# A compressed interaction network on eight cores: six gathers and a pause until strip 0, group 0 picked gather by gather, group 2 copied within SBUF, four ScalarE strips in subs 0 to 2

## The chip, the cores and the metric

The kernel runs on all 8 cores of one Trainium2 chip (two dies, cores 0 to 3 and 4 to 7). Each core takes 64 of the 512 samples and computes its part alone. The metric is the device time of the slowest core, in microseconds; lower is better.

## The reference

```python
e = jnp.stack([tbl_0[ids[:, 0]], ..., tbl_38[ids[:, 38]]], axis=1)   # 512 x 39 x 16
x0 = inputs
xk = inputs
outs = []
for W in filters:            # f0, f1, f2: (fields of x0 * fields of xk) x 128
    b, f, d = x0.shape
    g = xk.shape[1]
    z = jnp.einsum('bfd,bgd->bfgd', x0, xk).reshape(b, f * g, d)
    cur = jnp.einsum('bpd,pm->bmd', z, W)
    outs.append(cur)
    xk = cur
result = jnp.concatenate(outs, axis=1)
return jnp.sum(result, axis=-1)
...
h = jnp.concatenate([z, dense_ctx], axis=1)
h = jnp.maximum(h @ W_top1 + b_top1, 0.0)
h = jnp.maximum(h @ W_top2 + b_top2, 0.0)
y = h @ W_top3
```

Everything is float32. The weights f1 and f2 hold 39 x 128 x 128 numbers each.

## The kernel before

The 64 samples of a core form eight *subs* of 8 samples (128 columns: 8 samples by 16 dimensions), and the subs form five *groups*: groups 0 and 1 have one sub, groups 2, 3 and 4 two each. For each group the rows of the tables are gathered by indirect DMAs that GpSimd (POOL) issues (`found<-in_tables,rows`, 3 gathers for groups 0 and 1, 5 for the others, 21 in all). Before the change, 13 of them go ahead of everything else on POOL and the others stand between its additions.

**Layer 0** needs, for a group, x0 with its fields repeated three times (`thrice`) and seven tiles of x0 with its fields shifted (`shifted`). In groups 0 and 1 these come from TensorE: VectorE spreads the found rows (`spread`), TensorE picks x0 out of them (L809), ScalarE and VectorE split x0 into a high and a low half (`x_parts`, L663 and L535), TensorE selects thrice (L816) and the tiles (L829) with a matrix of ones and zeros into PSUM. In groups 2 to 4 the found rows go to a scratch tensor in DRAM (L404) and are read back as x0, thrice and shifted (L413, L415, L423). VectorE multiplies shifted and thrice (`products0`, L554) in four turns (two in group 1), and TensorE multiplies the products by w0 into the one PSUM bank `acc0` (`layer0`, L840). `turn_x0_t` (L795) transposes x0; `keep_x0_t` brings it to SBUF.

**Layer 1** is done in *strips*. Strip q belongs to sub q // 10 and covers four of the 39 fields: TensorE makes 128 x 512 numbers in one of seven PSUM banks. In subs 0 and 1 that are two passes of one float32 matmul (L866), from sub 2 on three matmuls of high and low halves (L880, L881, L884), for which the weights w1 are split piece by piece (five pieces): the high half on ScalarE (L656), the low half on VectorE (L518) or POOL (L466). Each strip is then multiplied by x0, field by field, either by ScalarE (`BY_ACT`, L711, whose results POOL adds up, L474) or by VectorE, which adds at once (L587, four instructions a strip). A sub is closed by three additions of POOL (L481, L484, L487), the next diagonal (L381), and a matmul (L897) ahead of strip 9 of the next sub. Layer 2 and the top network follow after strip 79.

**The order.** Every engine runs its own list in order, written by a loop over q. In it stand, at fixed q, the preparation of the next groups: the tables `SPLIT_AT`, `PICK_AT`, `THRICE_AT`, `TILES_AT`, `PRODUCTS_AT`, `X0_T_AT`, `LAYER0_AT` and `PLANS` say at which strip the halves of x0, the picks, the selections, the products and the matmuls of layer 0 of a group are issued, each ahead of strip q's own instruction on that engine. `GATHERS_IN` says behind which addition (u, k) of POOL a gather stands. SyncE (SP) issues the other loads in order: w1 in five pieces once group 0's gathers have landed, then per group the writes and reads, then w2 and the rest. ScalarE's queue loads w0 in two parts and the selection matrix. Twenty-one matmuls keep TensorE busy (`keep_warm`, L937) until the first pick.

## Time and profile before

| | |
|---|---|
| time, median of 3 runs | 124.88 us (123.07 to 125.28) |
| the profiled execution's own time | 123.32 us |
| its span, slowest core (core 7) | 121.5 us |
| spans of the eight cores | 112.2 to 121.5 us |
| PE / DVE / ACT / POOL busy, core 7 | 107.0 / 76.1 / 58.0 / 80.6 us |
| w1, five pieces, SP | four of 512 KB, one of 448 KB |
| gathers, POOL | 21, 21.3 us |
| HBM read | 10.75 MB |

PE is TensorE, DVE VectorE, ACT ScalarE. A busy time is the sum over an engine's instructions; an average over the whole span hides that the stages have different limits, so the rows below are cut by stage. Times in timelines count from the start of the span of the core named. Each engine's idle time before a group of instructions stands in brackets with what ended it. The granted clock is the share of full speed (2.4 GHz) that TensorE had.

### The profile page before, as it was taken

Reading aid. Unit: us, or ns where it says so; the run is one execution under the profiler, and the core shown is the slowest. Engines: PE = TensorE matmul, PEld = TensorE weight load, DVE = VectorE, ACT = ScalarE, POOL = GpSimd, SP = SyncE. Lnnn points to the kernel's source line nnn. Section 1 sums busy time; section 2 is a strip of 40 time slices with the busy share of each in tenths; the row PEclk is TensorE's granted clock in tenths of the full one; section 3 lists DMA queues with packets and bytes.
Section 4 is the critical chain, followed back from the end, with each engine's and each line's share of the span. In section 5 each row is a group of like instructions: output and inputs, shape, how many; then the busy total and the mean of one; then the engine's idle time right before and its main releaser. Section 6 shows DMA issues by size and latency. Waiting matters only on the chain.

```text
span 121.5 us, 1888 instructions; the slowest of 8 cores (112.2 to 121.5 us)
## 1 busy us (share of the span) xinstructions
PE 107.0 (88%) x578; PEld 79.0 (65%) x578; DVE 76.1 (63%) x206; ACT 58.0 (48%) x192; POOL 80.6 (66%) x78
## 2 busy tenths in 40 slices
PE   3982954999999996897599999989999999999992
PEld 2761733645474463585388888677888888887991
DVE  3005211726878999959949775968957895991010
ACT  0500130136976960678135468964658667712021
POOL 1877771000489999999999999999757959930000
PEclk9999555569999999999959999999999999999999
DMA  0671799217200022700000023799893000000000
GB/s 7 144 221 8 247 262 343 30 47 204 78 3 8 8 21 74 252 6 3 3 0 11 3 21 60 236 302 309 274 337 111 3 0 0 0 0 5 0 0 0
DMA packets 10067, 11.05 MB, mean 91 GB/s; under 512 B 4754, under 2 KB 8655, under 8 KB 9930
## 3 DMA queue, kind: packets, MB, share of 16 engines
q1 hardware_dynamic: 8982, 9.76, 27.0%
q10 hardware_dynamic: 404, 1.02, 2.9%
q0 software_dynamic: 672, 0.17, 1.4%
q8 instruction: 4, 0.07, 0.2%
q14 instruction: 5, 0.04, 0.1%
HBM read 10.75 MB, written 0.19 MB: 90 GB/s over the span
## 4 chain that ended last, share of the span: by engine, by line
PE 56%; DVE 15%; DMA 13%; another core or an unknown queue 5%; issue 5%; SPq 3%; ACTq 1%; ACT 0%; DVEq 0%
PE strip L866 9%; PE strip L884 8%; PE strip L880 8%; PE strip L881 8%; DVE z L554 7%; PE acc L840 6%; DMA w_mirror<-in_w_lower 5%; DVE scaled L587 5%; PE acc L913 4%; DMA shifted<-x_fields 4%; PE strip L897 3%; DMA found<-in_tables,rows 2%; DMA x_fields<-found 1%; DMA ids_sb<-in_ids 1%
## 5 line engine op out<-in xcount | busy, mean ns | idle before, releaser
L474 POOL TENSOR_TENSOR added<-added,product 128x512 f32<-128x512 f32 x22 | 30.0, 1365 | 18.4 <-ACT product L711 17.4
L587 DVE SCALAR_TENSOR_TENSOR scaled<-strip,x_t,scaled 128x128 f32<-128x128 f32 x128 | 35.4, 343 | 7.2 <-PE strip L884 4.9
L711 ACT ACTIVATE product<-strip,x_t 128x128 f32<-128x128 f32 x88 | 25.2, 372 | 16.8 <-PE strip L884 11.3
L880 PE MATMUL strip<-w_hi,x_hi 128*128 128x512 f32 (+1 forms) x60 | 27.4, 456 | 0.0
L458 POOL DMA_INDIRECT found<-in_tables,rows x21 | 21.3, 1015 | 4.8 <-issue 3.7
L884 PE MATMUL strip<-w_hi,x_lo 128*128 128x512 f32 (+1 forms) x60 | 23.9, 399 | 0.0
L881 PE MATMUL strip<-w_lo,x_hi 128*128 128x512 f32 (+1 forms) x60 | 23.8, 396 | 0.0
L840 PE MATMUL acc<-z,w 117*128 117x256 f32 (+1 forms) x70 | 17.6, 381 | 5.0 <-issue 3.2
L840 PEld LDWEIGHTS acc<-z,w 117*128 117x128 f32 x70 | 13.1, 220 | 10.9 <-DVE z L554 4.8
L866 PE MATMUL strip<-w_raw,x_first 128*128 128x512 f32 (+1 forms) x40 | 20.1, 626 | 0.0
L554 DVE TENSOR_TENSOR z<-shifted,thrice 117x512 f32<-117x512 f32 (+1 forms) x12 | 14.2, 1187 | 1.0 <-issue 1.0
L587 DVE SCALAR_TENSOR_TENSOR scaled<-strip,x_t,first 128x128 f32<-128x128 f32 x32 | 9.0, 344 | 7.7 <-PE strip L884 5.4
L881 PEld LDWEIGHTS strip<-w_lo,x_hi 128*128 128x128 f32 x60 | 11.6, 193 | 2.8 <-issue 0.2
L880 PEld LDWEIGHTS strip<-w_hi,x_hi 128*128 128x128 f32 x60 | 11.6, 193 | 2.6 <-issue 0.2
L884 PEld LDWEIGHTS strip<-w_hi,x_lo 128*128 128x128 f32 x60 | 11.6, 193 | 2.5
L711 ACT ACTIVATE first<-strip,x_t 128x128 f32<-128x128 f32 x32 | 9.2, 368 | 7.3 <-PE strip L884 4.0
L711 ACT ACTIVATE added<-strip,x_t 128x128 f32<-128x128 f32 x32 | 9.2, 373 | 5.2 <-PE strip L884 4.4
L866 PEld LDWEIGHTS strip<-w_raw,x_first 128*128 128x128 f32 x40 | 7.5, 203 | 5.9 <-issue 5.1
L937 PE MATMUL strip<-x_parts 103*128 103x512 f32 x24 | 8.9, 518 | 2.0 <-DVE x_parts L606 2.0
L481 POOL TENSOR_TENSOR added<-added,scaled 128x512 f32<-128x512 f32 x7 | 9.4, 1338 | 0.4
L937 PEld LDWEIGHTS strip<-x_parts 103*128 103x128 f32 x24 | 6.0, 254 | 3.4 <-DVE x_parts L606 2.0
L554 DVE TENSOR_TENSOR z<-strip,thrice 117x256 f32<-117x256 f32 (+1 forms) x4 | 1.6, 392 | 7.9 <-remote 6.8
(80 smaller groups left out, 104.4 us busy)
## 6 DMA issues: line engine op xcount, KB each, us to landing
w<-in_L_rec_f SPq DMA_DIRECT2D x1, 2496.0 KB, 13.0
shifted<-x_fields SPq DMA_DIRECT2D x9, 273.0 KB
w_raw<-in_L_rec_f SPq DMA_DIRECT2D x4, 512.0 KB
wt<-in_W_top SPq DMA_DIRECT2D x1, 768.0 KB, 14.7
wt<-in_W_top SPq DMA_DIRECT2D x1, 512.0 KB, 15.4
w_raw<-in_L_rec_f SPq DMA_DIRECT2D x1, 448.0 KB
w<-in_w_upper ACTq DMA_DIRECT2D x1, 409.5 KB
w_mirror<-in_w_lower ACTq DMA_DIRECT2D x1, 409.5 KB
```

The source lines that it names most:

```text
L458: pool.indirect_dma_start(out=found[:, n, :], out_offset=None, in_=a["tables"][:, :], in_offset=bass.IndirectOffsetOnAxis(ap=rows[:, n:n + ...
L474: pool.tensor_tensor(added[:, u % 2, :, :], added[:, u % 2, :, :], product[:, product_number(u, k) % PRODUCTS, :, :], ALU.add).then_inc(ad ...
L481: pool.tensor_tensor(added[:, u % 2, :, :], added[:, u % 2, :, :], scaled[:, u % 2, :, :], ALU.add).then_inc(add_step, 1)
L554: dve.tensor_tensor(z0[:, m % Z_SLOTS, 0:count * size].rearrange("p (t n) -> p t n", t=count), tiles_in, thrice[:, columns_of(g)].rearrang ...
L587: dve.scalar_tensor_tensor(into, strip[:, slot_of_strip(q) % Y_BANKS, j, :], x0_t[:, u, f:f + 1], onto, ALU.mult, ALU.add).then_inc(scale_ ...
L711: last = act.activation(into[:, j, :], strip[:, slot_of_strip(q) % Y_BANKS, j, :], ACT.Copy, scale=x0_t[:, u, f:f + 1])
L840: last = pe.matmul(acc0[:, 0:size], w0[:, t, :], z0[:, m % Z_SLOTS, size * k:size * k + size], start=(t == 0), stop=(t == T0 - 1))
L866: pe.matmul(into, x1_first[:, columns], w1_raw[:, of, :].rearrange("p f m -> p (f m)"), start=True, stop=True).then_inc(strip_ready, 1)
L880: pe.matmul(into, x1_hi[:, columns], hi, start=True, stop=False)
L881: pe.matmul(into, x1_hi[:, columns], lo, start=False, stop=False)
L884: pe.matmul(into, x1_lo[:, columns], hi, start=False, stop=True).then_inc(strip_ready, 1)
L937: pe.matmul(strip_flat[:, 0, :], x0_parts[:, N - P:N], x0_parts[:, N - BANK:N], start=True, stop=True)
```

## The change

- The gathers that go first are six (groups 0 and 1) and not 13. POOL then adds the two parts of w0 (before: VectorE), waits for strip 0, and only then issues group 2's five gathers. The ten others stand behind additions, at new places; group 4's last now stands in sub 3.
- SP loads the first piece of w1 when group 0's gathers have landed, the others when group 1's have. ScalarE's queue loads the selection matrix first, and the second part of w0 only when the matrix is there.
- Group 0: each gather has its own semaphore; VectorE spreads and TensorE picks gather by gather; thrice is picked straight from the spread rows (`pick_thrice`, with a repeated picking matrix that ScalarE makes) and not selected from x0's halves.
- Group 2 leaves the scratch tensor: SP copies its five gathers within SBUF to x0 (`move`), and TensorE selects thrice and the tiles as in groups 0 and 1. All its tiles pass through the bank acc0, one turn at a time.
- In subs 0 to 2 ScalarE has four strips of ten (0, 3, 5, 8), not five; VectorE six. The first piece of w1 is split at strips 1 and 3, inside the strip loop. z0 has four slots, not three; one warm-up matmul goes.
- The places of each group's preparation stand in one table by group, at absolute strips.

```diff
+GATHERED_IN = [[1] * GATHERS[0], [GATHERS[1]], [1] * GATHERS[2]] + [[count - 1, 1] for count in GATHERS[3:]]
 PICKED = 2
+SELECTED = 3
...
-Z_SLOTS = 3
+Z_SLOTS = 4
...
-BY_ACT = ((0, 2, 4, 6, 8),) * (SUBS - 2) + ((0, 3, 5, 8), (0, 2, 4, 6))
+BY_ACT = ((0, 3, 5, 8),) * 3 + ((0, 2, 4, 6, 8),) * (SUBS - 5) + ((0, 3, 5, 8), (0, 2, 4, 6))
-HIGH_W1_AT = {3: 1, 6: 2, 11: 3, 14: 4}
-LOW_W1_AT = {9: 1, 15: 2}
+HIGH_W1_AT = {1: 0, 4: 1, 7: 2, 11: 3, 14: 4}
+LOW_W1_AT = {3: 0, 9: 1, 15: 2}
...
-WARM_UP = 21
+WARM_UP = 20
...
-SPLIT_AT = (None, None, 10, 26, 46)
-PICK_AT = 2
-X0_LOW_AT = 3
-THRICE_AT = 4
-TILES_AT = (4, 6)
-PRODUCTS_AT = (5, 7)
-X0_T_AT = 8
-LAYER0_AT = 9
-GATHERS_AHEAD = FIRST_GATHER[3] + 2
-GATHERS_IN = {(0, 0): 1, (0, 1): 1, (0, 2): 1, (1, 0): 1, (1, 1): 1, (1, 2): 1, (2, 0): 1, (2, 2): 1}
+W0_FIRST = 4
+GATHERS_AHEAD = FIRST_GATHER[2]
+GATHERS_BEHIND = FIRST_GATHER[3]
+GATHERS_IN = {(0, 0): 2, (0, 1): 2, (1, 0): 1, (1, 1): 1, (2, 0): 1, (2, 1): 1, (3, 0): 1, (3, 1): 1}
...
-    (STRIPS, 4): Plan(3, [2, 3, 5, 7], [6, 7, 8, 9], 9),
-    (2 * STRIPS, 4): Plan(8, [8, 10, 12, 14], [11, 13, 15, 17], 18),
+    1: Plan(split=2, thrice=4, tiles=(4, 6), products=(5, 7), x0_t=8, kept=8, layer0=(9, 9), x1=9),
+    2: Plan(split=11, thrice=12, tiles=(13, 14, 15, 16), products=(14, 15, 16, 17), x0_t=12, kept=12,
+            layer0=(18, 18, 19, 19), x1=19),
+    3: Plan(split=28, tiles=(), thrice=None, x0_t=29, kept=30, products=(34, 35, 36, 37), layer0=(36, 37, 38, 39), x1=39),
+    4: Plan(split=48, tiles=(), thrice=None, x0_t=49, kept=50, products=(51, 52, 54, 55), layer0=(53, 54, 56, 57), x1=58),
...
+            def move(g):
+                for k in range(GATHERS[g]):
+                    sp.wait_ge(gathered[g][k], 16)
+                    begin, end = AT_ONCE[g] * k, min(AT_ONCE[g] * k + AT_ONCE[g], FIELDS)
+                    sp.dma_start(x0[begin:end, columns_of(g)].rearrange("f (b d) -> f b d", d=D),
+                                 found[0:(end - begin) * GROUP_B[g], FIRST_GATHER[g] + k, :]).then_inc(x0_in[g], 16)
...
-            sp.wait_ge(gathered[0], 16 * GATHERS[0])
-            for i in range(W1_PIECES):
+            wait_gathered(sp, 0)
+            load_w1(0)
+            wait_gathered(sp, 1)
+            for i in range(1, W1_PIECES):
                 load_w1(i)
-            for g in range(PICKED, GROUPS):
+            for g in range(PICKED, SELECTED):
+                move(g)
+            for g in range(SELECTED, GROUPS):
                 write(g)
...
+            pool.wait_ge(w0_in, 32)
+            for tiles in (slice(0, W0_FIRST), slice(W0_FIRST, T0)):
+                pool.tensor_tensor(w0[:, tiles, :], w0[:, tiles, :], w0_mirror[:, tiles, :], ALU.add).then_inc(w0_ready, 1)
+            pool.wait_ge(strip_ready, 1)
+            for n in range(GATHERS_AHEAD, GATHERS_BEHIND):
+                gather(n)
             pool.wait_ge(mask_in, 16)
-            later = GATHERS_AHEAD
+            later = GATHERS_BEHIND
...
-            def spread_found(g):
+            def spread_found(g, part):
+                begin, count = sum(GATHERED_IN[g][:part]), GATHERED_IN[g][part]
                 dve.wait_ge(mask_in, 16)
-                dve.wait_ge(gathered[g], 16 * GATHERS[g])
-                at_least(dve, x0_picked, g)
-                shape = [P, GATHERS[g], SUB_B, D]
-                dve.tensor_tensor(spread[:],
-                                  found[:, FIRST_GATHER[g]:FIRST_GATHER[g + 1], :].rearrange("p k (o d) -> p k o d", o=1).to_broadcast(shape),
+                dve.wait_ge(gathered[g][part], 16 * count)
+                at_least(dve, thrice_turned, g)
+                shape = [P, count, SUB_B, D]
+                dve.tensor_tensor(spread[:, begin:begin + count, :, :],
+                                  found[:, FIRST_GATHER[g] + begin:FIRST_GATHER[g] + begin + count, :]
+                                  .rearrange("p k (o d) -> p k o d", o=1).to_broadcast(shape),
                                   mask[:].rearrange("p (k b d) -> p k b d", k=1, d=1).to_broadcast(shape),
                                   ALU.mult).then_inc(spread_ready, 1)
...
-                if g < PICKED:
+                if g < SELECTED:
                     dve.wait_ge(thrice_ready, g + 1)
...
-            dve.wait_ge(w0_in, 32)
-            dve.tensor_tensor(w0[:], w0[:], w0_mirror[:], ALU.add).then_inc(w0_ready, 1)
             dve.wait_ge(select_in, 16)
             dve.tensor_copy(select[:], select_raw[0:PART_ROWS, :]).then_inc(select_ready, 1)
-            spread_found(0)
+            for part in range(GATHERS[0]):
+                spread_found(0, part)
             low_x0(0)
             for i in range(TURNS[0]):
                 products0(0, i)
-            low_w1(0)
...
-                if q == 1:
-                    spread_found(1)
-                if q == X0_LOW_AT:
-                    low_x0(1)
-                if q in PRODUCTS_AT:
-                    products0(1, PRODUCTS_AT.index(q))
-                if q == STRIPS:
-                    sum_x1(1)
-                if q in SPLIT_AT:
-                    low_x0(SPLIT_AT.index(q))
-                if g is not None:
-                    if n in plan.products:
-                        products0(g, plan.products.index(n))
-                    if n == plan.x1:
-                        low_x1(g)
+                if q == SPREAD_AT:
+                    spread_found(1, 0)
+                for g, plan in PLANS.items():
+                    if q == plan.split + (g < PICKED):
+                        low_x0(g)
+                    if q in plan.products:
+                        products0(g, plan.products.index(q))
+                    if q == plan.x1:
+                        if g >= PICKED:
...
+            act.dma_start(select_raw[:], a["select"]).then_inc(select_in, 16)
             act.dma_start(w0[:], a["w0_upper"]).then_inc(w0_in, 16)
+            act.wait_ge(select_in, 16)
             act.dma_start(w0_mirror[:], a["w0_lower"]).then_inc(w0_in, 16)
-            act.dma_start(select_raw[:], a["select"]).then_inc(select_in, 16)
 
             act.wait_ge(parts_set, 1)
             act.copy(y[:], x0_parts[0:1, N - OWN:N].bitcast(F32))
+            act.wait_ge(pick_in, 16)
+            act.copy(pick_thrice_of[:],
+                     pick[:].rearrange("p k (f o) -> p k f o", o=1).to_broadcast([P, GATHERS[0], FIELDS, PER_TILE])
+                     ).then_inc(pick_thrice_ready, 1)
...
+                of_gathers = range(GATHERS[g])
+                for k in of_gathers:
+                    if g == 0:
+                        pe.wait_ge(spread_ready, k + 1)
...
+            def pick_thrice():
+                pe.wait_ge(pick_thrice_ready, 1)
+                for k in range(GATHERS[0]):
+                    last = pe.matmul(thrice_bank[0][0:ROWS, :],
+                                     pick_thrice_of[:, k, :, :].rearrange("p f j -> p (f j)"),
+                                     spread[:, k, :, :].rearrange("p b d -> p (b d)"),
+                                     start=(k == 0), stop=(k == GATHERS[0] - 1))
+                last.then_inc(thrice_turned, 1)
...
+                if g >= PICKED and i == 0:
+                    pe.wait_ge(thrice_ready, g + 1)
+                    pe.wait_ge(x0_t_ready, g + 1)
...
+                if i == 0 and PICKED <= g < SELECTED:
+                    pe.wait_ge(z0_ready, TURNS_BEFORE[g + 1])
...
             keep_warm(WARM_UP)
             pick_x0(0)
+            pick_thrice()
             keep_warm(WARM_PARTS)
             pe.wait_ge(select_ready, 1)
-            select_thrice(0)
+            pe.wait_ge(x0_hi_ready, 1)
+            pe.wait_ge(x0_lo_ready, 1)
             for i in range(TURNS[0]):
                 select_tiles(0, i)
             keep_warm(WARM_PRODUCTS)
-            pe.wait_ge(w0_ready, 1)
             for i in range(TURNS[0]):
+                pe.wait_ge(w0_ready, 1 if tiles_of(0, i)[-1] < W0_FIRST else 2)
```

What the tables do to VectorE's list in sub 0, from its first strip (L587 or L609 `first`) to the first product of group 1. Before:

```order
L587 SCALAR_TENSOR_TENSOR scaled<-strip,x_t,first 128x128 [waits strip_ready,product_step,x0_t_ready]
L587 SCALAR_TENSOR_TENSOR scaled<-strip,x_t,first 128x128 x3
L535 TENSOR_TENSOR x_parts<-acc,x_parts 39x128 [waits x0_hi_ready]
L587 SCALAR_TENSOR_TENSOR scaled<-strip,x_t,scaled 128x128 [waits scale_step,strip_ready]
L587 SCALAR_TENSOR_TENSOR scaled<-strip,x_t,scaled 128x128 [waits scale_step] x3
L554 TENSOR_TENSOR z<-acc,thrice 117x384 [waits l0_step,shifted_turned,thrice_ready]
```

The same stretch in the change:

```order
L609 SCALAR_TENSOR_TENSOR scaled<-strip,x_t,first 128x128 [waits strip_ready,product_step,x0_t_ready]
L609 SCALAR_TENSOR_TENSOR scaled<-strip,x_t,first 128x128 x3
L609 SCALAR_TENSOR_TENSOR scaled<-strip,x_t,scaled 128x128 [waits scale_step,strip_ready]
L609 SCALAR_TENSOR_TENSOR scaled<-strip,x_t,scaled 128x128 [waits scale_step] x3
L538 TENSOR_TENSOR w_lo<-w_raw,w_hi 128x1024 [waits w1_hi_ready]
L557 TENSOR_TENSOR x_parts<-acc,x_parts 39x128 [waits x0_hi_ready]
L609 SCALAR_TENSOR_TENSOR scaled<-strip,x_t,scaled 128x128 [waits scale_step,strip_ready]
L609 SCALAR_TENSOR_TENSOR scaled<-strip,x_t,scaled 128x128 [waits scale_step] x3
L576 TENSOR_TENSOR z<-acc,thrice 117x384 [waits l0_step,shifted_turned,thrice_ready]
```

The low half of group 1's x0 (`x_parts`) has moved behind strip 2 and the split of w1's first piece, and the first product (`z`) behind strip 4.

VectorE's list in sub 1 of the change, from strip 12 to the last product of group 2 (before, the products read `shifted` in SBUF, and only the first of them waited for anything but layer 0):

```order
L576 TENSOR_TENSOR z<-acc,thrice 117x512 [waits l0_step,shifted_turned,thrice_ready]
L609 SCALAR_TENSOR_TENSOR scaled<-strip,x_t,scaled 128x128 [waits scale_step,strip_ready]
L609 SCALAR_TENSOR_TENSOR scaled<-strip,x_t,scaled 128x128 [waits scale_step] x3
L538 TENSOR_TENSOR w_lo<-w_raw,w_hi 128x1024 [waits w1_hi_ready]
L576 TENSOR_TENSOR z<-acc,thrice 117x512 [waits l0_step,shifted_turned,thrice_ready] x2
L609 SCALAR_TENSOR_TENSOR scaled<-strip,x_t,scaled 128x128 [waits scale_step,strip_ready]
```

And TensorE's list there, from the selection in front of strip 12 to the one in front of strip 16:

```order
L848 MATMUL acc<-x_parts,select_sb 128x256 [waits out0_ready,x0_lo_ready,x0_hi_ready]
L810 MATMUL acc<-select_sb,x_parts 128x40 x2
L905 MATMUL strip<-w_raw,x_first 128x512 [waits w1_in_1,x1_first_ready,product_step]
L865 MATMUL acc<-x_parts,select_sb 128x256 [waits x0_t_ready,thrice_ready]
L865 MATMUL acc<-x_parts,select_sb 128x256
L905 MATMUL strip<-w_raw,x_first 128x512 [waits w1_in_1,x1_first_ready,scale_step]
L865 MATMUL acc<-x_parts,select_sb 128x256 [waits z0_ready]
L865 MATMUL acc<-x_parts,select_sb 128x256
L905 MATMUL strip<-w_raw,x_first 128x512 [waits w1_in_2,x1_first_ready,scale_step]
L865 MATMUL acc<-x_parts,select_sb 128x256 [waits z0_ready]
L865 MATMUL acc<-x_parts,select_sb 128x256
```

Each later selection (L865) waits for `z0_ready`, the product of the turn before; before the change no such matmul stood between these strips.

## Rows read from the trace of the kernel before

**Rows 1.** Cores: span and mean granted TensorE clock.

```profile
core 0: 112.2 us, clock 1.000
...
core 3: 116.4 us, clock 0.955
...
core 7: 121.5 us, clock 0.930
```

**Rows 2.** Timeline, VectorE, core 7: start, us, instruction, [idle before <-releaser].

```profile
17.62 0.42 DVE L554 TENSOR_TENSOR z<-strip,thrice 117x256 f32<-117x256 f32 x1 [3.16 <-remote]
```

**Rows 3.** Stages, core 7: stretch, us, busy PE PEld DVE ACT POOL, clock, DMA share, GB/s.

```profile
9.00:12.00 3.00, 0.52 (x5) 0.55 (x6) 1.81 (x3) 0.00 (x0) 2.25 (x3) 1.00 0.12 9
12.00:16.00 4.00, 3.74 (x17) 3.10 (x16) 0.71 (x2) 0.90 (x3) 3.19 (x4) 0.56 0.79 249
```

**Rows 4.** Stages, core 0, ahead of its first pick.

```profile
9.00:12.00 3.00, 1.94 (x11) 1.06 (x9) 1.71 (x4) 0.26 (x1) 2.39 (x3) 1.00 0.35 64
```

**Rows 5.** Timeline, TensorE, core 7: strips 0 and 1.

```profile
23.62 3.21 PE L866 MATMUL strip<-w_raw,x_first 128*128 128x512 f32 x4
```

**Rows 6.** Stages, core 0: strips 0 to 9, strips 10 to 19.

```profile
15.85:28.00 12.15, 12.15 (x49) 6.77 (x50) 8.98 (x24) 8.45 (x27) 7.39 (x7) 1.00 0.49 123
28.00:42.00 14.00, 12.44 (x39) 6.64 (x39) 12.65 (x27) 8.04 (x26) 13.47 (x11) 1.00 0.47 125
```

**Rows 7.** Timeline, TensorE, core 0, in strips 0 to 8.

```profile
15.85 1.95 PE L866 MATMUL strip<-w_raw,x_first 128*128 128x512 f32 x4 [0.17 <-issue]
...
19.93 0.62 PE L816 MATMUL acc<-x_parts,select_sb 103*128 103x128 f32 x1
...
20.73 1.93 PE L866 MATMUL strip<-w_raw,x_first 128*128 128x512 f32 x4
22.56 0.66 PE L829 MATMUL acc<-x_parts,select_sb 103*128 103x128 f32 x4
...
24.47 0.54 PE L795 MATMUL acc<-select_sb,x_parts 103*128 103x40 f32 x1
```

**Rows 8.** Timeline, VectorE, core 0.

```profile
18.29 1.13 DVE L587 SCALAR_TENSOR_TENSOR scaled<-strip,x_t,first 128x128 f32<-128x128 f32 x4 [1.14 <-ACT first L711]
19.45 0.28 DVE L535 TENSOR_TENSOR x_parts<-acc,x_parts 39x128 fp32r<-39x128 f32 x1
...
23.74 0.68 DVE L554 TENSOR_TENSOR z<-acc,thrice 117x512 f32<-117x512 f32 x1
...
35.17 1.21 DVE L518 TENSOR_TENSOR w_lo<-w_raw,w_hi 128x1024 fp32r<-128x1024 f32 x1
36.30 1.75 DVE L554 TENSOR_TENSOR z<-shifted,thrice 117x512 f32<-117x512 f32 x1
```

**Rows 9.** Timeline, ScalarE, core 0.

```profile
22.85 1.06 ACT L656 CAST w_hi<-w_raw 128x1024 fp32r<-128x1024 f32 x1
24.17 1.14 ACT L711 ACTIVATE product<-strip,x_t 128x128 f32<-128x128 f32 x4 [0.26 <-PE strip L866]
...
27.73 0.40 ACT L663 CAST x_parts<-x 39x256 fp32r<-39x256 f32 x1
```

**Rows 10.** Chain that ended last, core 7: start, us, what.

```profile
75.13 4.46 DMA shifted<-x_fields
...
81.34 0.99 DVE z L554
```

**Rows 11.** Timeline, POOL, core 7.

```profile
66.74 1.23 POOL L458 DMA_INDIRECT found<-in_tables,rows  x1
68.00 1.28 POOL L481 TENSOR_TENSOR added<-added,scaled 128x512 f32<-128x512 f32 x1
...
71.35 4.17 POOL L474 TENSOR_TENSOR added<-added,product 128x512 f32<-128x512 f32 x3
```

**Rows 12.** Stages, core 7, behind a gap in TensorE's work.

```profile
57.00:59.00 2.00, 0.08 (x2) 0.04 (x1) 1.97 (x2) 0.61 (x3) 1.91 (x3) 1.00 0.05 4
...
61.00:64.00 3.00, 3.00 (x10) 2.50 (x9) 1.66 (x4) 1.14 (x6) 2.84 (x4) 0.55 0.00 0
```

107 lines of the change are left out of this document (53 added, 54 removed).

## The prediction

> **What bounds the kernel now.** I read the cores first. The profiled execution took 123.32 us on a slowest core of 121.5 us, but core 0 did the same program in 112.2 and core 3 in 116.4 [rows 1]. So the time is a maximum over eight cores that differ by 9 us, and the question is where they part. The VectorE timeline of core 7 shows it: before strip 0 the four products of group 0 stand apart, one of them after 3.16 us of idleness that the profile can only call "remote" [rows 2]. The stage table gives the second cause: from 9 to 12 us TensorE is busy 0.52 us on core 7 and 1.94 us on core 0, and afterwards core 7 runs at a granted clock of 0.56 in 12 to 16 us, between the two levels of 1.2 and 2.4 GHz, where core 0 still has the full clock [rows 3, 4]. Strip 0 starts at 23.62 us on core 7 and at 15.85 on core 0 [rows 5, 7]; that is 7.8 of the 9.3 us between the two spans. Everything behind strip 0 takes nearly the same time on both: 121.5 - 23.62 = 97.9 and 112.2 - 15.85 = 96.4 us.
>
> Behind strip 0 I use core 0, whose clock never falls. In strips 0 to 9 (12.15 us) TensorE is busy all the time. In strips 10 to 19 (14.0 us) TensorE is busy 12.44 and VectorE 12.65 [rows 6]: both are close to full, and the products of group 2 stop TensorE for about 1.6 us. That is the stretch on which the change works.
>
> **The change, part by part.** *Ahead of strip 0.* Spreading gather by gather takes two thirds of the spread, and the addition of w0, off VectorE's way to the first pick. The new selection of thrice costs TensorE something like the four small matmuls of group 1 (0.80 us from 19.93 to 20.73 [rows 7]) behind that pick, and the selection of the tiles now waits for it. I take 0.6 us of gain on a core without trouble. POOL adds w0 behind its six gathers, 1.26 us each [rows 11]; that is while VectorE still spreads and TensorE selects, and the first half of w0 should be there for the first product. Bounds: nothing, and 1.6 us. The larger part is the disturbance. The weight load now sends one piece of five until the gathers of group 1 have landed, and POOL issues seven gathers fewer while the products of group 0 run. TensorE has also more to do in 9 to 12 us. No row shows what makes the "remote" waits, so I bound the slowest core: all disturbances gone, 112.2 - 0.6 = 111.6; the clock loss of core 3 stays, 116.4 - 0.6 = 115.8; nothing changes, 121.5 - 0.6 = 120.9. I take the middle of the first two and 1 us for the worst of eight: 114.7, or **-6.8 us**.
>
> *Strips 0 to 9.* The change gives VectorE strip 2 and the low half of the first weight piece, both ahead of the low half of group 1's x0, which TensorE awaits in front of strip 4. VectorE's first strip starts 18.29 - 15.85 = 2.4 us after strip 0; then come 1.13 for that strip, 1.13 for strip 2, 1.21 for the split and 0.28 for the low half [rows 8]: 6.2 us. Before, TensorE went on at 19.93, that is 4.1 [rows 7]: **+2.2** with the wake-up. Next, TensorE wants product 0 of group 1. It used to stand ahead of VectorE's strip of that moment; now it stands behind strip 4, which TensorE makes only after the selection: 0.80 + 0.9 + 1.13 + about 0.7 = 3.5 us, where it was 22.56 - 19.93 = 2.6: **+0.9**. The same for product 1 behind strip 6: 0.5 + 0.9 + 1.13 + 0.68 = 3.2 where it was 24.47 - 22.56 = 1.9: **+1.2** [rows 7, 8]. TensorE was full here, so nothing hides these: +4.3 us.
>
> *Strips 10 to 19.* Group 2's products now read PSUM (0.68 us for 512 columns) and not SBUF (1.75) [rows 8], which saves VectorE about 3 us, and it gets one strip more (1.13). But all seven tiles pass through the one bank of acc0, so each selection waits for the product before it, and TensorE cannot run ahead. The waits, one after the other:
> - In front of strip 12: strip 10 (0.9), ScalarE's strip (1.14), its high weight half (1.06), its high half of x0 (0.40), VectorE's low half (the same shape, so 0.4), wake-ups 0.3 [rows 9]. That is 4.2; two strips cover 1.8. Wait 2.4.
> - In front of strip 14: VectorE's strip 12 and product 0, 1.13 + 0.68, against 1.1 of tiles and strip 13. Wait 0.7.
> - In front of strip 15: strip 14, the weight split and product 1, 1.13 + 1.21 + 0.68. Nothing else for TensorE. Wait 3.1.
> - In front of strip 18: strip 16 and product 3, 1.7 with the wake-up, against strip 17. Wait 0.8.
> Sum 7.0. The new selections are eight matmuls of 256 columns; at four small ones in 0.80 [rows 7] I take 1.2. The old waits of 1.6 go. **+6.6 us**. The copies of group 2 within SBUF cost nothing: five gathers behind strip 0 end 6 us after it, and ScalarE wants the data some 19 us after it; without that cover each would cost what a write to the scratch tensor costs. The adds that POOL loses were not waited for either.
>
> *Strips 20 on.* What is late next is group 4's last gather. It moves from behind sub 2's last add to behind sub 3's second. In POOL's queue that is one closing of a sub more (68.00 to 71.35, 3.35 us) and one gather more (1.26), and as many adds of 1.39 [rows 11]. With POOL somewhat less behind I take 4.0 later, counted from strip 20. From that gather, at 66.74, to the landing of the shifted rows at 75.13 + 4.46 = 79.59 is 12.85 us, and VectorE, busy with its strip, took product 0 at 81.34 [rows 10, 11]. So of the 4.0 the first 1.7 are free and 2.3 are not. Two strips (1.4) now run ahead of that product, and VectorE has part of a strip to catch up behind it (0.4): **+1.3 us**.
>
> Sum: 123.3 - 6.8 + 4.3 + 6.6 + 1.3 = 128.7. The profiled execution lies 1.6 us below the median of the three runs (124.88), inside their spread; I round up to **129 us**.
>
> **The rivals.**
> - *The busiest engine decides, not the order (faster).* VectorE's work in strips 0 to 19 falls, and if its queue keeps ahead so that TensorE never waits, the stretch costs TensorE's work alone: -1.6 + 1.2 = -0.4. Then 123.3 - 6.8 - 0.4 + 1.3 = 117.4 us. For it: VectorE is busy 12.65 of 14.0 us there now, and that load goes down [rows 6]. Against it: in-order queues, as worked out; it decides if the seven waits sum to under about 3 us. The Trainium skill, Perfetto Trace Analysis, section Identifying Performance Opportunities, would have it so: work on the engine with the highest occupancy first. By that rule the relief of VectorE brings a gain.
> - *It cancels (within 2%).* The start is clean on all eight cores (121.5 to 111.6, -9.9) and the waits come to 8 instead of 10.9: 123.3 - 9.9 + 8 + 1.3 = 122.7 us. For it: core 0 shows that a clean start exists. Against it: seven cores of eight miss it now.
> - *The start stays slow (slower).* The remaining pieces of w1 still flood the queues while the first strips run, and the waits only move: -1.5 instead of -6.8, about 134 us. For it: nothing in the trace names the cause [rows 2].
> - *The clock falls in the new waits (slower, on top).* At 57 to 59 us core 7's TensorE was busy 0.08 of 2 us, and in 61 to 64 its granted clock was 0.55 [rows 12]; three microseconds at the lower level cost about 1.5. The waits of 2.2, 2.4 and 3.1 us are of that size. The Trainium skill, TensorE: Matmul & The Clock Gate, section Why this matters for your kernels, warns of idle gaps between bursts. Core 0 kept its clock through the same gap, so I leave it in the range, not in the sum.
>
> **How the numbers follow.** Forecast 0.42, with its own range of 125 to 132. Busiest engine 0.22, cancels 0.16, start stays slow 0.20; the clock is spread over them. About 2% is what a measurement of this kernel can tell from no change. So faster 0.22, same 0.16, slower 0.62. The range reaches down past the middle of the cancelling and into the fast case, and up to the slow start: 119 to 134 us.
>
> **What would show it.** Right: strip 0 on the slowest core near 17 us and no "remote" wait above 1 us on VectorE; TensorE idle in front of strips 4, 12 and 15 by 2 to 3 us each, the one before strip 15 ended by a product of VectorE; strips 0 to 9 near 16.5 us and 10 to 19 near 20.5 where they are 12.15 and 14.0; the z rows of group 2 at 0.68 us. Wrong: TensorE full in strips 10 to 19, or strip 0 still above 21 us, or group 4's shifted rows landing before VectorE reaches strip 51.

## The result and the profile after

| | before | after |
|---|---|---|
| time, median | 124.78 us (123.07 to 125.28) | 139.75 us (138.97 to 142.24) |
| ratio after to before | | 1.126, 95% interval 1.106 to 1.146 |
| profiled execution, slowest span | 123.32, core 7 121.5 us | 138.97, core 6 137.2 us |
| spans of the eight cores | 112.2 to 121.5 us | 129.3 to 137.2 us |
| PE / DVE / ACT / POOL busy, slowest core | 107.0 / 76.1 / 58.0 / 80.6 us | 114.8 / 73.1 / 55.8 / 76.1 us |

Slower, as forecast, but by 15 us and not by 4: the time lies outside the range. VectorE, ScalarE and POOL all have less work than before, and the kernel takes longer. In many executions of every kernel here the cores of one die take longer, at a lower granted clock, than those of the other, and the medians include such executions.

The stage table of the slowest core, before (core 7) and after (core 6), in the columns of [rows 3], cut at strip 0, strip 10 and strip 20. Before:

```profile
23.62:37.00 13.38, 13.38 (x50) 7.24 (x50) 8.78 (x23) 8.42 (x27) 4.50 (x4) 0.90 0.27 76
37.00:51.00 14.00, 12.49 (x39) 6.69 (x39) 13.52 (x27) 8.09 (x26) 13.48 (x11) 1.00 0.26 70
51.00:121.50 70.50, 65.87 (x440) 53.36 (x438) 48.03 (x147) 37.91 (x134) 49.65 (x47) 0.98 0.26 74
```

After:

```profile
12.00:16.00 4.00, 2.97 (x13) 2.51 (x13) 1.25 (x2) 0.53 (x2) 0.81 (x1) 0.55 0.25 95
21.18:39.10 17.92, 15.06 (x50) 7.55 (x50) 10.36 (x29) 8.24 (x23) 9.50 (x9) 0.86 0.16 45
39.10:63.80 24.70, 18.37 (x48) 9.73 (x47) 11.14 (x31) 7.67 (x23) 10.98 (x11) 0.79 0.02 2
63.80:137.20 73.40, 66.15 (x440) 53.10 (x438) 44.98 (x151) 36.96 (x130) 46.97 (x46) 0.98 0.28 84
```

Stretch by stretch the two slowest cores differ by -2.4 us up to strip 0 (21.18 against 23.62), +4.5 in strips 0 to 9, +10.7 in strips 10 to 19 and +2.9 behind them: 15.7, the whole difference of the spans. The clock column shows a thing that the sum of the prediction has nowhere: 0.55 in 12 to 16 us, 0.86 in strips 0 to 9, 0.79 in strips 10 to 19. The other cores show what the clock does to a stretch. In strips 0 to 9 cores 5 and 7, at 1.00, took 16.4 us, 4.3 more than core 0 before; core 3, at 0.90, took 17.2 and core 2, at 0.81, 18.0. Strips 10 to 19 took 22.1 us at 0.92 (core 7), 22.9 to 23.0 at 0.85 (six cores) and 24.6 at 0.79 (core 6).

**The waits in strips 0 to 19.** The timeline of TensorE, on core 5 in strips 0 to 9 and on core 3 behind them (against [rows 7]; L848 selects thrice, L865 the tiles, L810 transposes x0, L879 is layer 0, L905 a strip):

```profile
23.06 0.30 PE L848 MATMUL acc<-x_parts,select_sb 103*128 103x128 f32 x1 [1.90 <-DVE x_parts L557]
...
26.28 0.66 PE L865 MATMUL acc<-x_parts,select_sb 103*128 103x128 f32 x4 [0.82 <-DVE z L576]
...
29.67 0.29 PE L810 MATMUL acc<-select_sb,x_parts 103*128 103x40 f32 x1 [0.96 <-DVE z L576]
```

```profile
37.08 0.35 PE L848 MATMUL acc<-x_parts,select_sb 103*128 103x256 f32 x1 [2.60 <-ACT x_parts L677]
...
38.62 1.02 PE L905 MATMUL strip<-w_raw,x_first 128*128 128x512 f32 x2
40.34 0.52 PE L865 MATMUL acc<-x_parts,select_sb 103*128 103x256 f32 x2 [0.70 <-DVE z L576]
...
44.66 0.79 PE L865 MATMUL acc<-x_parts,select_sb 103*128 103x256 f32 x2 [2.95 <-DVE z L576]
45.25 1.91 PE L905 MATMUL strip<-w_raw,x_first 128*128 128x512 f32 x2
...
50.68 1.97 PE L879 MATMUL acc<-z,w 117*128 117x256 f32 x8 [0.28 <-DVE z L576]
```

The brackets are the waits that the prediction worked out one by one: 1.90, 0.82 and 0.96 ahead of strips 4, 6 and 8; 2.60, 0.70, 2.95 and 0.28 (0.74 on cores 5 and 6) ahead of strips 12, 14, 15 and 18. The row behind the wait of 2.95 shows what it costs besides: strip 15, two matmuls of 512 columns, takes 1.91 us where strip 13 takes 1.02, and the stage row of this core shows the clock at 0.50, its lower level of 1.2 GHz:

```profile
32.60:55.50 22.90, 16.37 (x46) 8.45 (x46) 11.02 (x31) 7.62 (x23) 10.88 (x11) 0.85 0.02 2
44.00:48.00 4.00, 3.34 (x6) 1.76 (x7) 1.30 (x3) 0.80 (x4) 0.00 (x0) 0.50 0.00 0
```

**The start.** VectorE's third spread of group 0 and POOL's additions of w0, on core 6 and on core 3:

```profile
8.17 0.53 DVE L549 TENSOR_TENSOR spread<-found,mask_sb 128x128 f32<-128x128 f32 x2 [2.16 <-DMA found<-in_tables,rows]
10.02 2.95 DVE L549 TENSOR_TENSOR spread<-found,mask_sb 128x128 f32<-128x128 f32 x1 [1.32 <-DMA found<-in_tables,rows]
...
10.60 2.22 POOL L511 TENSOR_TENSOR w<-w,w_mirror 117x512 f32<-117x512 f32 x2
...
13.03 0.65 PE L827 MATMUL strip<-spread,pick_sb 128*39 128x128 f32 x2 [3.82 <-DVE spread L549]
```

```profile
10.44 0.29 DVE L549 TENSOR_TENSOR spread<-found,mask_sb 128x128 f32<-128x128 f32 x1 [1.05 <-DMA found<-in_tables,rows]
...
10.88 2.23 POOL L511 TENSOR_TENSOR w<-w,w_mirror 117x512 f32<-117x512 f32 x2 [0.60 <-issue]
```

The same instruction takes 0.29 us on core 3, where it ends before POOL adds, and 2.95 on core 6, where it ends at 12.97, just behind POOL's two additions (10.60 + 2.22 = 12.82). On seven of the eight cores it took 1.21 to 2.95 us. TensorE waits 3.82 us for it on core 6, and its clock is at about half from there to strip 0 (0.55 in 12 to 16 us). On cores 2, 3 and 5 the clock stayed at 1.00 in 12 to 16 us, and strip 0 started at 15.4 to 17.4 us. There is no "remote" wait like those of [rows 2] on any core.

**Group 4.** The chain of waits on core 6, the counterpart of [rows 10, 11], from the last gather to product 0:

```profile
84.67 2.55 DMA found<-in_tables,rows
...
88.25 1.72 DMA x_fields<-found
...
92.86 4.19 DMA shifted<-x_fields
...
97.31 1.36 issue
98.67 0.70 DVE z L576
99.41 1.13 PE acc L879 x4
```

The gather stands at 84.67, 20.9 us behind strip 20 (63.80); before it was 66.74 - 51.0 = 15.7. The product starts at 98.67 and TensorE waits: 0.91 us on core 6 and 0.83 on core 5, 2.18 to 2.95 on the others (2.86 on core 3).

### The profile page after: what moved, and what is told of

It reads as the page before. It is cut to its first block, busy times and chain, and to the rows that moved or that the text cites. A ratio compares the mean times of both kernels' runs of the same rounds, so it can differ in the third digit from the quotient of the medians.

```text
span 137.2 us, 1921 instructions; the slowest of 8 cores (129.3 to 137.2 us)
## 1 busy us (share of the span) xinstructions
PE 114.8 (84%) x590; PEld 82.7 (60%) x590; DVE 73.1 (53%) x219; ACT 55.8 (41%) x182; POOL 76.1 (55%) x77
## 3 DMA queue, kind: packets, MB, share of 16 engines
q1 hardware_dynamic: 7549, 8.73, 20.9%
q10 hardware_dynamic: 404, 1.02, 2.5%
## 4 chain that ended last, share of the span: by engine, by line
PE 42%; DMA 6%; issue 4%; DVE 3%; POOL 3%; SPq 3%; ACT 1%; ACTq 0%; POOLq 0%
PE strip L920 7%; PE strip L923 7%; PE strip L919 7%; PE acc L879 5%; PE acc L952 3%; PE strip L905 3%; DMA shifted<-x_fields 3%; PE strip L936 3%; POOL added L488 2%; DMA found<-in_tables,rows 2%; DMA x_fields<-found 1%; DVE z L576 1%; DVE scaled L609 1%; SPq L432 1%; POOL found L472 1%
## 5 line engine op out<-in xcount | busy, mean ns | idle before, releaser
L609 DVE SCALAR_TENSOR_TENSOR scaled<-strip,x_t,scaled 128x128 f32<-128x128 f32 x140 | 38.6, 343 | 18.1 <-PE strip L905 10.9
L488 POOL TENSOR_TENSOR added<-added,product 128x512 f32<-128x512 f32 x19 | 24.5, 1292 | 25.9 <-ACT product L728 25.6
L728 ACT ACTIVATE product<-strip,x_t 128x128 f32<-128x128 f32 x76 | 21.7, 368 | 25.6 <-PE strip L905 13.6
L472 POOL DMA_INDIRECT found<-in_tables,rows x21 | 21.5, 1023 | 15.3 <-PE strip L905 10.5
L905 PE MATMUL strip<-w_raw,x_first 128*128 128x512 f32 (+1 forms) x40 | 25.1, 746 | 0.0
L879 PE MATMUL acc<-z,w 117*128 117x256 f32 (+1 forms) x70 | 16.0, 372 | 2.1 <-DVE z L576 2.1
L879 PEld LDWEIGHTS acc<-z,w 117*128 117x128 f32 x70 | 12.6, 218 | 6.1 <-DVE z L576 4.0
L609 DVE SCALAR_TENSOR_TENSOR scaled<-strip,x_t,first 128x128 f32<-128x128 f32 x32 | 9.0, 344 | 9.0 <-PE strip L923 5.3
L905 PEld LDWEIGHTS strip<-w_raw,x_first 128*128 128x128 f32 x40 | 8.5, 242 | 5.4 <-issue 4.9
L865 PEld LDWEIGHTS acc<-x_parts,select_sb 103*128 103x128 f32 x14 | 3.3, 288 | 8.8 <-DVE z L576 7.8
L865 PE MATMUL acc<-x_parts,select_sb 103*128 103x128 f32 (+1 forms) x14 | 5.6, 511 | 3.0 <-DVE z L576 3.0
```

What stands on the lines that cost most here:

```text
L472: pool.indirect_dma_start(out=found[:, n, :], out_offset=None, in_=a["tables"][:, :], in_offset=bass.IndirectOffsetOnAxis(ap=rows[:, n:n + ...
L488: pool.tensor_tensor(added[:, u % 2, :, :], added[:, u % 2, :, :], product[:, product_number(u, k) % PRODUCTS, :, :], ALU.add).then_inc(ad ...
L609: dve.scalar_tensor_tensor(into, strip[:, slot_of_strip(q) % Y_BANKS, j, :], x0_t[:, u, f:f + 1], onto, ALU.mult, ALU.add).then_inc(scale_ ...
L728: last = act.activation(into[:, j, :], strip[:, slot_of_strip(q) % Y_BANKS, j, :], ACT.Copy, scale=x0_t[:, u, f:f + 1])
L865: last = pe.matmul(turn_bank[g][i][:, size * k:size * k + size], select[:, columns:columns + P], x0_parts[:, columns_of(g)], start=True, s ...
L879: last = pe.matmul(acc0[:, 0:size], w0[:, t, :], z0[:, m % Z_SLOTS, size * k:size * k + size], start=(t == 0), stop=(t == T0 - 1))
```

## The experiments

The kernel before took 124.63 to 125.34 us on the chips of these runs, and 127.09 on that of a5, a6, b1 and c1. There its seven executions spread from 124.58 to 127.77, so a difference of 3 us from it, or between runs on two chips, says little by itself; the lengths of the stretches say more. Times are medians; "strips 10 to 19" is the time from strip 10 to strip 20 in the profiled execution.

**a1: w0 added behind the third spread.**

```diff
             pool.wait_ge(w0_in, 32)
+            pool.wait_ge(spread_ready, GATHERS[0])
             for tiles in (slice(0, W0_FIRST), slice(W0_FIRST, T0)):
```

> The changed kernel, but POOL adds w0 only after VectorE has spread all three gathers of group 0. In the changed kernel the third spread took 1.21 to 2.95 us on seven cores, where POOL's addition of w0 ran beside it, and 0.29 us on core 3, where it did not. Theory (the addition beside it stretches the spread, and TensorE's clock falls in the gap): the third spread takes 0.3 us on all cores, TensorE waits at most 1 us ahead of its last picks, strip 0 starts at 15.4 to 16.5 us on every core (17 at most), about 135 us. Rival (late gathers or the weight loads stretch it): the third spread stays above 1.2 us on some cores, strip 0 at 17 to 21 us, 139 to 140 us. Second rival (w0 is now late): TensorE waits for w0, strip 0 at 17 on all cores, about 136 us.

Measured: 135.25 us. The third spread took 0.29 us on all eight cores; strip 0 started at 14.7 to 15.7 us on seven of them (five of the eight had started at 18.9 or later in the changed kernel). One started at 19.0: there TensorE waited 1.55 us for the first spread, and its clock fell. The collision is shown, and the kernel is 4.5 us faster than the changed one, close to the 4.4 us that the forecast of the start lacked. It is POOL's addition that stretches the spread and not the gather ahead of it, as core 2 of this run shows: the spread stands inside POOL's last gather and takes 0.29 us.

```profile
9.81 0.29 DVE L550 TENSOR_TENSOR spread<-found,mask_sb 128x128 f32<-128x128 f32 x1 [1.35 <-DMA found<-in_tables,rows]
...
9.38 0.95 POOL L472 DMA_INDIRECT found<-in_tables,rows  x1 [0.30 <-issue]
```

An early strip 0 has a price of its own, since four pieces of w1 wait for group 1's gathers: on this core TensorE then waited 1.33 us for a piece, and 2.56 on a core of a6.

**a2: the waits filled.**

```diff
+FILL_AT = {4: 7, 12: 10, 15: 12}
...
+                if q in FILL_AT:
+                    fill(q)
                 for g, plan in PLANS.items():
```

`fill(q)` issues that many matmuls of 512 columns, whose results nobody reads.

> The changed kernel with matmuls of no use put into TensorE's three long waits: 7 ahead of strip 4, 10 ahead of strip 12, 12 ahead of strip 15. The waits themselves stay. Theory (each wait is paid twice, once as the wait and once as the lower clock behind it): the granted clock stays at 1.00 from strip 2 to strip 20, strips 0 to 9 take 16 instead of 17.2 us and strips 10 to 19 20.3 instead of 23.0, about 136 us. Rival (the chain of products sets the pace, and the slower TensorE is hidden behind it): clock restored, but the stretches stay within 0.5 us, 139 to 140 us. Second rival (the filling delays the selections): 141 us.

Measured: 136.88 us. Strips 10 to 19 took 21.1 to 21.2 us on all cores, at a clock of 1.00 on core 3:

```profile
36.20:57.30 21.10, 19.11 (x68) 11.48 (x68) 11.05 (x31) 7.62 (x23) 10.93 (x11) 1.00 0.02 2
48.00:52.00 4.00, 3.54 (x10) 1.33 (x9) 2.01 (x7) 1.14 (x4) 1.08 (x1) 1.00 0.00 0
```

In the changed kernel they took 22.1 to 24.6. So of 22.9 us 1.8 are the clock, and 3.5 of the 24.6 of the slowest core. What is left, 21.1, is 7.1 us more than before the change, close to the 6.6 of the forecast. In strips 0 to 9 the fill kept the clock too: cores 1 and 2 took 16.4 us at 1.00. Five cores began with the clock still low from the start (16.7 to 17.4), and one waited 1.30 us for w1 (17.8). The changed kernel took 16.4 us there on the cores that kept their clock and 17.2 to 18.0 on the six that lost it, so the theory's double price holds there as well, as some 0.8 us (core 3).

**a3: group 2 through the scratch tensor again.**

```diff
-SELECTED = 3
+SELECTED = 2
-    2: Plan(split=11, thrice=12, tiles=(13, 14, 15, 16), products=(14, 15, 16, 17), ...
+    2: Plan(split=10, tiles=(), thrice=None, ..., products=(12, 13, 15, 17), layer0=(16, 17, 18, 19), ...
-            pool.wait_ge(strip_ready, 1)
```

> The changed kernel with group 2 as before: gathered without the pause, written to the scratch tensor and read back as x0, thrice and shifted, its products at strips 12, 13, 15 and 17. All else as changed (four strips of ScalarE, w1's first piece in the loop, w0 on POOL, groups 3 and 4). Theory (the one bank that all tiles of group 2 pass makes strips 10 to 19 long): they fall from 23.0 to 14 to 15.5 us, strips 0 to 9 stay at 17, about 131 us. Rival (the four-six split of the strips or the weight splits load VectorE too much there): strips 10 to 19 stay above 18 us, 135 us or more. Second rival (its rows are now late, since the gathers stand behind w0): a wait for shifted of 1 to 3 us ahead of product 0.

Measured: 134.5 us. Strips 10 to 19 took 15.7 to 17.2 us, the others stayed (strips 0 to 9: 16.4 to 19.8). The path of group 2 costs 6 to 7 us there. The time fell by 5.3 us and not by 9. The start is as bad as in the changed kernel (five cores start strip 0 at 20.5 us or later, core 6 at 21.1 in both), so it explains none of that. On core 6, the slowest in both, strips 10 to 19 are 8.9 us shorter and all behind strip 20 is 4.3 us longer (77.7 against 73.4): TensorE waits 2.62 us ahead of the transposition of group 3's x0 and 2.86 for group 4's product, where it waited 1.90 and 0.91.

**a4: two weight splits later.** `LOW_W1_AT = {3: 0, 9: 1, 15: 2}` becomes `{8: 0, 9: 1, 18: 2}`.

> The changed kernel with two of VectorE's splits of w1 later: the first piece ahead of strip 8 instead of strip 3, the third ahead of strip 18 instead of strip 15. Theory (VectorE's list decides TensorE's waits one for one): the wait ahead of strip 4 falls from 1.9 to 0.7 us, the one ahead of strip 15 from 2.95 to 1.75, and with less of the clock lost the time falls by 2.4 to 4 us, to about 136.5. Rival (ScalarE's and TensorE's part of the chain binds, not VectorE's): the waits shrink by less than 0.4 us each and the time stays at 139 to 140. Second rival: the split at 8 delays group 1's end instead and the gain is given back by strip 10.

Measured: 139.21 us, the four executions from 136.12 to 139.88; the profiled one is that of 136.12. Its start is little better than that of the changed kernel (strip 0 at 14.4 to 20.6 us). The trace on core 5 shows the waits one for one:

```profile
22.61 0.30 PE L848 MATMUL acc<-x_parts,select_sb 103*128 103x128 f32 x1 [0.77 <-issue]
...
37.60 0.35 PE L848 MATMUL acc<-x_parts,select_sb 103*128 103x256 f32 x1 [3.21 <-issue]
...
44.76 0.50 PE L865 MATMUL acc<-x_parts,select_sb 103*128 103x256 f32 x2 [1.82 <-DVE z L576]
```

1.90 has become 0.77 and 2.95 has become 1.82, 1.13 each, and the wait ahead of strip 12 has grown by 0.61, since everything comes to it earlier. VectorE's list makes these waits. At the full clock strips 0 to 9 took 15.3 us on five cores instead of 16.4; at a clock of 0.85 strips 10 to 19 took 22.3 to 22.7 instead of 22.9. How much of these 1.1 and 0.4 us reaches the time, and whether the forecast of 136.5 held, four executions that differ by 3.8 us don't tell.

**a5: five strips of ScalarE,** on a1: `BY_ACT = ((0, 2, 4, 6, 8),) * (SUBS - 2) + ...`, as before.

> The kernel of a1_w0_late (135.25 us; strips 0 to 9 in 16.4 to 18.9 us, strips 10 to 19 in 22 to 23.5), with five strips of ScalarE in subs 0 to 2 as before the change. Theory (VectorE's extra strip stands ahead of what TensorE waits for, and each such wait shrinks by a strip, 1.13 us): ahead of strip 4 -1.1, ahead of strip 15 -1.1, ahead of strips 6 and 14 about -0.5 each; strips 0 to 9 about 15, strips 10 to 19 about 21, 131.5 to 132.5 us. Rival (ScalarE, with its high halves, is then the one that is late): the waits keep their sum within 0.7 us and the time stays at 134.5 to 136.

Measured: 132.8 us. Strips 0 to 9 fell from 16.4 to 13.5 on most cores. Strips 10 to 19 rose to 23.7 to 26.6: the waits there are 3.10, 1.81 and 1.82 (core 1), in sum 6.7 where they were 6.5, and the stretch follows the clock: 23.7 us at 0.86 (core 3), 26.6 at 0.74 (core 5). The theory held in the first stretch and the rival in the second.

**a6: the gathers and groups 3 and 4 back,** on a1.

```diff
-GATHERS_BEHIND = FIRST_GATHER[3]
-GATHERS_IN = {(0, 0): 2, (0, 1): 2, (1, 0): 1, (1, 1): 1, (2, 0): 1, (2, 1): 1, (3, 0): 1, (3, 1): 1}
+GATHERS_BEHIND = FIRST_GATHER[3] + 2
+GATHERS_IN = {(0, 0): 2, (0, 1): 1, (1, 0): 2, (1, 1): 1, (2, 0): 1, (2, 1): 1}
-    3: Plan(split=28, ..., products=(34, 35, 36, 37), ...
-    4: Plan(split=48, ..., products=(51, 52, 54, 55), ...
+    3: Plan(split=26, ..., products=(28, 30, 32, 34), ...
+    4: Plan(split=46, ..., products=(48, 50, 52, 54), ...
```

> The kernel of a1_w0_late, with seven gathers behind the pause and the other eight in subs 0 to 2, and the strips at which groups 3 and 4 are prepared as before the change. Theory (group 4's late last gather makes a wait at strips 52 to 53 of 2.9 us and then a lower clock, and is worth about 3 us of strips 20 to 79): from strip 20 to strip 79 57 instead of 59 to 62 us, no wait over 1.5 us at group 4's first product, about 132.5 us. Rival (what stretches strips 20 on is the backlog of strips 10 to 19, not the gathers): the time from strip 20 on stays within 0.7 us, 135 us.

Measured: 127.27 us, 8 us under a1 (which ran on another chip) where I had expected 3. From strip 20 to strip 79, core 3 in the changed kernel, before the change, and here:

```profile
55.50:114.30 58.80, 51.53 (x223) 40.65 (x222) 41.25 (x137) 34.25 (x120) 45.59 (x46) 1.00 0.35 105
```

```profile
45.90:101.10 55.20, 52.74 (x224) 42.00 (x222) 43.76 (x134) 35.35 (x124) 48.45 (x47) 0.97 0.35 97
```

```profile
54.80:107.40 52.60, 50.92 (x222) 40.72 (x221) 43.15 (x137) 33.92 (x120) 44.06 (x44) 1.00 0.32 96
```

58.80, 55.20 and 52.60 us. No product of groups 3 and 4 is waited for any more. So the late gathers and places cost 6.2 us against the same kernel without them, 2.3 of it in strips 20 to 39 (21.75 against 19.48 on core 3), where group 3 is prepared, for which the forecast had no term.

Against the kernel before, 2.6 us are gained, and this gain I had not seen. Nearly all of it comes without any of the edits. In b1 below, the kernel before with eight more warm-up matmuls, cores 4 and 5 took 19.6 us for strips 10 to 19, and then 68.0 and 68.3 behind strip 20, where the kernel before takes 70.5. Core 4, the two stretches:

```profile
28.60:48.20 19.60, 15.17 (x40) 7.77 (x39) 17.04 (x28) 8.31 (x26) 18.75 (x15) 0.83 0.37 87
48.20:116.20 68.00, 63.89 (x440) 52.27 (x438) 46.80 (x145) 37.64 (x133) 43.22 (x43) 1.00 0.25 75
```

The same split stands in c1: behind strip 20 it took 70.5 to 71.9 us on the three cores with 13.9 us for strips 10 to 19, and 67.9 to 69.5 on the five with 18.2 or more. That the engines which TensorE waits for catch up while strips 10 to 19 are long is not shown apart, but fits its waits: the one at strip 28 is 0.88 us on this core 4 and 0.70 in a6, 1.91 on core 3 before the change, where the clock falls as well. So some 2 to 2.5 us of what strips 10 to 19 lose come back behind them.

**a7: group 2 alone,** on c1 below: `SELECTED = 3`, its plan as in the change, and the pause.

> The kernel of c1_start_alone (120.21 us) with the one other part of the change that concerns group 2: five gathers behind the pause, copied within SBUF, thrice and tiles selected by TensorE through acc0. Strips, weight splits, groups 3 and 4 as before the change. Theory (the selection through one bank is what makes strips 10 to 19 long, whatever stands around it): strips 0 to 9 as in c1, 12.2 to 14 us; strips 10 to 19 23 to 26 us with three waits of 2 to 3 us, ended by the x0 halves and by products of VectorE; from strip 20 to 79 53 us; 122 to 125 us. Rival (the long stretch came from the other edits around it, the moved weight split and the strips): strips 10 to 19 under 18 us and faster than c1, under 118 us.

Measured: 129.98 us, 5 above the kernel before on that chip (124.96), where c1, on its chip, is below it. Strips 10 to 19 took 23.6 to 26.3 us on all cores, as the theory said, and the rest behind them 67.1 to 68.0. What the 122 to 125 us lacked stands elsewhere: on cores 1 and 3, the slowest, strips 0 to 9 took 19.1 and 17.5 us with "remote" waits of 5.15 and 5.00 us on ScalarE near 30 us, behind the gathers that follow the pause.

**d1: each product at its own selection,** on a6: `products=(14, 15, 16, 17)` becomes `(13, 14, 15, 16)`.

> The kernel of a6_gathers_back (127.27 us; strips 10 to 19 in 22.5 us), with group 2's four products one place earlier in VectorE's list: each at the strip of its own selection (13, 14, 15, 16, not 14 to 17), so ahead of the strip of VectorE that it stood behind. The bank and all work are the same. Theory 1 (VectorE's list order makes the waits: the product stands behind a strip that TensorE makes only after the selection, and behind the weight split): the wait ahead of strip 15 falls from 2.95 us to about 0.7 to 1.3 and the later ones to under 1 us; strips 10 to 19 at 18 to 19.5 us, about 124 us. Theory 2 (the one bank makes the waits, in whatever order): the sum of TensorE's waits in sub 1 stays within 1 us of 6.4, strips 10 to 19 at 22 us or more, 127 us.

Measured: 124.15 us, 3.1 under a6, on another chip. Strips 10 to 19 fell from 22.5 to 22.9 us to 18.3 to 19.2. TensorE on core 3 in sub 1:

```profile
35.35 0.35 PE L849 MATMUL acc<-x_parts,select_sb 103*128 103x256 f32 x1 [2.17 <-ACT x_parts L678]
...
38.60 0.50 PE L866 MATMUL acc<-x_parts,select_sb 103*128 103x256 f32 x2 [0.70 <-DVE z L577]
...
42.91 0.38 PE L866 MATMUL acc<-x_parts,select_sb 103*128 103x256 f32 x1 [1.61 <-DVE z L577]
```

2.95 has become 1.61, the others stay under 1 us, and the sum falls from 6.3 to 4.5. On this core the clock stays at 1.00 through the stretch, where it was 0.85 in a6. Bank and work are the same: theory 1 holds (though it had the wait at 0.7 to 1.3), and the order of one list made a third of the waits and the clock behind them.

**d2: all repairs.** On d1: group 1's products at 4 and 6, splits at 8 and 18, 25 warm-ups.

> The kernel of d1_products_first with the same done for group 1 (products at strips 4 and 6), both weight splits moved (8 and 18) and 25 warm-up matmuls: the change with all that the runs so far blame repaired, group 2 still within SBUF and four strips of ScalarE in subs 0 to 2. Theory: strip 0 at 15 to 16.5 us on all cores, strips 0 to 9 at 13 to 14 us, strips 10 to 19 at 17 to 19, 53 behind: 116 to 120 us, level with or under c1_start_alone (120.21). Rival (the waits for the halves of x0 at strips 4 and 12, 0.8 and 3.2 us, and the clock behind them remain): 121 to 124 us.

Measured: 126.77 us, above d1. Strips 0 to 9 took 13.0 to 15.0 us on six cores, but 19.4 and 19.5 on cores 5 and 7, where a wait like those of [rows 2] stood in ScalarE's list:

```profile
30.57 0.19 ACT L702 COPY x_t<-acc 128x40 f32<-128x40 f32 x1 [4.76 <-remote]
```

From strip 30 to 40 all cores took 12.0 us, 1.3 more than in d1: group 3's first three products took 1.50, 2.03 and 1.75 us on core 3, beside POOL's additions, where they took 0.68, 1.33 and 1.67 in d1. Neither theory had either.

**b1: 29 warm-up matmuls,** in the kernel before, where it had 21.

> The kernel before, with 29 matmuls of no use ahead of the first pick instead of 21; nothing else. Theory A (the gap of 1 to 2.7 us ahead of the picks of group 0 costs the clock, and through it 3 to 4 us of the start on five cores): the granted clock stays full until strip 0, strip 0 at 15.5 to 17 us on cores 0 to 4, the remote waits of cores 5 to 7 stay (strip 0 at 19 to 20 there), about 121.5 us. Theory B (the remote waits are the cores' own late wake-ups in the weight burst and set the slowest core): 124 to 125 us, no difference that can be measured.

Measured: 125.6 us against 127.09. Cores 4 to 7 now started strip 0 at 16.4 to 17.7, and cores 0 to 3 at 23.2 to 25.3 with remote waits of 1.7 to 3.1 us on VectorE. Theory B: the fill moves no slowest core. That the waits stand on the other die than in the first profile is not the fill's doing: on this chip cores 0 to 3 of the kernel before were the longer ones too (by their median), in each of its seven executions.

**b2: the pause alone,** in the kernel before.

```diff
-            for n in range(GATHERS_AHEAD):
+            for n in range(FIRST_GATHER[2]):
+                gather(n)
+            pool.wait_ge(strip_ready, 1)
+            for n in range(FIRST_GATHER[2], GATHERS_AHEAD):
                 gather(n)
```

> The kernel before, where POOL issues six gathers, waits for strip 0, and only then the next seven. Open: what ended the remote waits of the start, which stood on one die in two profiles of kernels with 13 gathers at once (up to 5.2 us) and in none of the profiles with six. Theory A (the gathers beside the weight load make the cores' wake-ups late): no remote wait over 1 us on VectorE ahead of strip 0, strip 0 at 16 to 19 us on all cores; group 2's rows are then 3 to 6 us late, so strips 10 to 19 take 18 us or more; 118 to 124 us. Theory B (the weight load alone makes them): remote waits of 3 us or more on some die remain, and with group 2's rows late the time is 126 us or more.

Measured: 126.58 us, no gain over the 124.96 of the kernel before beside it. No remote wait on VectorE ahead of strip 0 on any core; but on cores 1 and 3 one of 3.6 us on ScalarE at 31 us, behind the seven gathers that now ran there. Group 2's rows were late: strips 10 to 19 took 17.7 to 22.4 us.

**b3: the weights behind group 1,** in the kernel before: pieces two to five wait for `gathered[1]`.

> The kernel before, where the weights' pieces two to five are loaded only when group 1's gathers have landed, as in the change; the 13 gathers stay. Theory A of the run before (the gathers beside the load): the remote waits remain on some die, strip 0 at 19 to 24 us there, 124 us. Theory B (the weight load during group 0's start): no remote wait over 1 us, strip 0 at 16 to 19 us on all cores (19 where the clock falls in the gap ahead of the picks), 119 to 121 us.

Measured: 126.75 us. The remote waits stayed, on VectorE of core 1:

```profile
17.89 0.42 DVE L556 TENSOR_TENSOR z<-strip,thrice 117x256 f32<-117x256 f32 x1 [3.23 <-remote]
20.80 0.42 DVE L556 TENSOR_TENSOR z<-strip,thrice 117x256 f32<-117x256 f32 x1 [2.49 <-remote]
22.34 0.29 DVE L556 TENSOR_TENSOR z<-strip,thrice 117x128 f32<-117x128 f32 x1 [1.11 <-remote]
```

With b2 this settles for the start: it is the run of gathers that brings them, and six gathers avoid them; the order of the weights does not. They stand in all three profiles of kernels with 13 gathers at once, and in none of the sixteen with six does VectorE show one ahead of strip 0. What the gathers do to the other engines' wake-ups no run shows.

**c1: the start of the change alone.** a1 with group 2 as in a3, and strips, splits, gathers and groups 3 and 4 as before the change.

> Only the start of the change: six gathers first, w0 added on POOL (behind the third spread), group 0 spread and picked gather by gather, thrice picked, weights behind group 1's gathers, four slots of z0. Group 2 through the scratch tensor, no pause, five strips of ScalarE, the weight splits, the places of groups 2 to 4 and the later gathers as before the change. Theory (start good, rest bad): strip 0 at 15 to 16 us on at least six cores (a later one where the clock falls in the gap ahead of the picks), strips 0 to 79 as before the change, 96 to 98 us behind strip 0, 115 to 118 us, faster than both. Rival (seven gathers during the products of group 0 and the weight burst bring the remote waits back): strip 0 at 18 to 22 us on some cores, 120 to 124 us. Second rival (with the start earlier, group 2's and 3's rows are late for the strips): a wait of 2 us or more at strip 12 or 28, 119 us.

Measured: 120.21 us against 127.09 (124.58 at its fastest). Strip 0 at 14.7 to 17.6 us on all cores, no large remote wait ahead of it. But strips 10 to 19 took 13.9 us on three cores and 18.2 to 22.2 on five: group 2's rows landed after VectorE had come to strip 12 (it idled up to 3.88 us ahead of the first product), and products were stretched to 2.8 and 3.5 us.

**c2: group 2's products later,** on c1: products at (14, 15, 17, 18), layer 0 at (17, 18, 19, 19), the third split at 12, 25 warm-ups.

> The kernel of c1_start_alone with three table entries changed: group 2's products at strips 14, 15, 17 and 18 (not 12, 13, 15, 17) and its layer 0 at 17, 18, 19, 19, since on four cores its rows landed after VectorE had come to strip 12 and TensorE then waited up to 3.9 us and lost its clock; the third weight split at strip 12 instead of 15; 25 warm-up matmuls instead of 20. Theory: strip 0 at 15 to 16.5 us on all cores with the full clock, strips 10 to 19 at 14 to 16 us on all cores, 114 to 117 us. Rival (the products are then too late for layer 0, and the wait moves to strip 19): strips 10 to 19 at 18 us or more, 119 to 121 us.

Measured: 122.6 us against 124.96. Four cores took 14.0 to 14.8 us for strips 10 to 19 and four 19.6 to 21.9. VectorE's third product of group 2, on a core of the first kind and one of the second, with POOL's split beside it:

```profile
37.62 0.72 DVE L575 TENSOR_TENSOR z<-shifted,thrice 117x512 f32<-117x512 f32 x1
...
37.75 2.80 POOL L479 TENSOR_TENSOR w_lo<-w_raw,w_hi 128x1024 fp32r<-128x1024 f32 x1
```

```profile
36.74 3.46 DVE L575 TENSOR_TENSOR z<-shifted,thrice 117x512 f32<-117x512 f32 x2 [1.82 <-issue]
...
41.16 3.77 DVE L575 TENSOR_TENSOR z<-shifted,thrice 117x512 f32<-117x512 f32 x1
...
36.86 2.79 POOL L479 TENSOR_TENSOR w_lo<-w_raw,w_hi 128x1024 fp32r<-128x1024 f32 x1
...
41.08 1.27 POOL L487 TENSOR_TENSOR added<-added,product 128x512 f32<-128x512 f32 x1
42.30 2.08 POOL L479 TENSOR_TENSOR w_lo<-w_raw,w_hi 128x896 fp32r<-128x896 f32 x1
```

The product reads two operands from SBUF, as the spread did: 0.72 us when it is first by 0.13 us, 3.77 when it meets POOL's additions and splits.

**c3: POOL's splits one addition later,** on c2.

> The kernel of c2_later_products (122.6 us; strips 10 to 19 in 14 us on four cores and 19.5 to 22 on the other four), with POOL's two weight splits one addition later in sub 1. On a slow core the first two products of group 2 took 3.46 us and the third 3.77 beside such a split of 2.79, on a fast one 1.83 and 0.72. Theory (VectorE's products from SBUF are stretched by POOL's split beside them): no product of 512 columns above 2 us at strips 12 to 18 on at least six cores, strips 10 to 19 at 14 to 16 us there, 115 to 118 us. Rival (the rows land late on those cores, and that alone decides): strips 10 to 19 stay at 19 us or more on some cores, 120 to 123 us.

Measured: 123.04 us against 125.34. Strips 10 to 19 took 16.2 to 18.2 us on all eight cores. On each core one product of 3.4 to 3.8 us was left, now the third or the fourth: the collision had moved. Both theories got half. Neither c2 nor c3 is faster than c1.

**c5 and c4: the start alone again, and with 25 warm-ups.**

> The kernel of c1_start_alone unchanged, in more rounds on another chip, since it is the version that is to beat both. Theory (a real gain): 119 to 121 us where the kernel before takes 124.5 to 125.5, a ratio of 0.95 to 0.97. Rival (its 0.946 came from disturbed runs of the kernel before on that chip): a ratio over 0.98.

> c1_start_alone with 25 warm-up matmuls instead of 20, nothing else. Two of its eight cores started strip 0 at 17.2 and 17.6 us, with the clock at 0.5 to 0.74 in 12 to 16 us behind a gap ahead of the picks; the others at 14.7 to 15.8. Theory: strip 0 at 14.7 to 16.3 us on all cores with the full clock; the slowest core was one with an early strip 0 and late rows of group 2, so the time stays within 1 us of c1_start_alone on the same chip. Rival (the gap's clock is on the slowest core after all): 2 us faster.

Measured: 120.43 us, ratio 0.963 with an interval of 0.950 to 0.977, and 119.85 us, ratio 0.955 (0.931 to 0.978), beside 124.92. By its interval c5 is faster than the kernel before; for c4 a gain of 2% isn't certain. Both are far under the changed kernel. c5 ran on the chip of c1 after all, beside eleven executions of the kernel before. In c4 no core started strip 0 later than 16.8 us (17.5 in c5), and the two times can't be told apart.

## Why the prediction was right or wrong

- **Busiest engine, and cancels: wrong.** VectorE's load went down (76.1 to 73.1 us) and the time went up, by the in-order lists, as the prediction had argued against its own rival. VectorE led in strips 10 to 19 only (12.65 against 12.44 us on core 0); over the span TensorE is the busiest (107.0 us), and its time rose to 114.8.
- **Waits in strips 0 to 9: right.** 2.2, 0.9 and 1.2 forecast (the last is 1.3 by its own terms, 3.2 less 1.9), 1.90, 0.82 and 0.96 measured; +4.3 forecast for the stretch, +4.5 measured on the slowest core and +4.3 at the full clock. a4 and a5 show the cause (VectorE's list).
- **Waits in strips 10 to 19: right; the term of the stretch: wrong.** 2.4, 0.7, 3.1 and 0.8 forecast, 2.60, 0.70, 2.95 and 0.28 measured, in sum 7.0 and 6.5. But the stretch took 10.7 us more on the slowest core, not 6.6. The step that failed is "so I leave it in the range, not in the sum": the clock behind the waits. It fell on every core with the wait of 2.95 us. a2, where it stays at 1.00, takes 21.1 us on all cores, so the clock is 3.5 us of the slowest core's 24.6 and 1.8 of the 22.9 of most others; 0.5 us stay unexplained. That core 0 had kept its clock through one gap was no ground to leave it out. The Trainium skill, TensorE: Matmul & The Clock Gate, section Why this matters for your kernels, warns of idle gaps between bursts, and here the trace agrees: 0.50 in 44 to 48 us, behind the wait of 2.95 us on core 3.
- **The start: wrong.** "-6.8 us" was -2.4: strip 0 of the slowest core stood at 21.18 us, above the 21 that the prediction had named as a sign of being wrong. The direction was right and the remote waits went, as b2 shows by the pause alone. The step that failed is "POOL adds w0 behind its six gathers ...; that is while VectorE still spreads": I took this overlap as cover, and it was a collision of 2.7 us with a fall of the clock behind it. a1 takes it away and gives 4.5 us back. The rows had hinted at it: a product of 512 columns took 0.68 us from PSUM and 1.75 from SBUF [rows 8]. The prediction took the difference for the price of SBUF ("saves VectorE about 3 us"). From SBUF it takes 0.68 too where POOL does no arithmetic beside it; core 0's took 1.75, from 36.30 on, beside the addition of POOL shown below and the split behind it. The Trainium skill, SBUF — State Buffer, section Who interferes with whom, says that a VectorE instruction with two inputs in SBUF contends with a GpSimd instruction that reads SBUF. The spread is one and the addition of w0 the other, and the 0.29 us alone and 2.95 beside it agree.

```profile
35.17 2.33 POOL L474 TENSOR_TENSOR added<-added,product 128x512 f32<-128x512 f32 x1
```

- **Group 4's gather: right in kind, too small.** Forecast 4.0 us later from strip 20, measured 5.2; the wait was 2.2 to 2.95 us on six cores where the sum had 1.3, and on cores 2 and 7 the clock was at 0.60 and 0.53 in 93 to 97 us, behind it. Group 3's new places had no term and cost 2.3 us. a6 shows 6.2 us for all that was moved there, of which the difference to the kernel before (+2.9 on the slowest core) shows less, since 2.6 us come back from the longer strips 10 to 19.
- **The sum and the range.** The terms add up to +5.4 us and the spans differ by 15.7. Of the 10.3 between, 4.4 are the start, 4.1 strips 10 to 19, 1.6 all behind strip 20 and 0.2 strips 0 to 9. The upper end of the range, 134, took the rivals one at a time. The collision, the clock and groups 3 and 4 came together.

## What to carry to other kernels

When a step is moved beside another engine's work, ask first whether both read the same memory from engines that get in each other's way; an overlap that looks like cover can cost ten times the instruction. A wait of TensorE is to be priced with the slower matmuls that can stand behind it: here strips 10 to 19 took 21.1 us at a clock of 1.00 and 24.6 at 0.79. A stretch that gets longer can give part of it back in the next one (2 to 2.5 us here). In a list that runs in order, put what an engine waits for ahead of what can wait: one place earlier (d1) was worth 4 us of strips 10 to 19 and 3 us of the time here, with no work removed.

## What was not expected of the hardware

- A multiplication of 128 columns from two SBUF operands took 0.29 us alone and up to 2.95 beside additions on POOL, one of 512 columns 0.68 to 0.72 and up to 3.77. Beside a gather of POOL they took 0.28 to 0.37 and 0.68 to 0.73. The same product of 512 columns with its tiles in PSUM took 0.68 to 0.69 us in all nineteen profiles, also in the 101 cases where POOL added or split beside it, and the last one of group 2 in the changed kernel, of 256 columns, 0.41 beside a POOL split of 2.35.
- The stretched spread of core 6 has its start at 10.02 us and POOL's first addition at 10.60, and yet it ended behind both additions. By the recorded starts VectorE was first, by 0.58 us, twice what it needs; why it lost wasn't tried. The same spread, as early in POOL's last gather but with an addition behind it that waits for the spread, took 0.29 us (a1, core 2).
- Waits that the profile calls remote (up to 5.2 us) go with runs of gathers: ahead of strip 0 with 13 gathers (on ScalarE up to 9.9 us in b1), late in strips 0 to 9 with the seven gathers behind strip 0 (b2, a7, d2), and on the cores of one die at a time. a6 and d1 have those seven gathers as well and no such wait, so the gathers alone don't make them there.
